# Two graph layers on one core: heavy groups interleaved with light ones, degrees counted in the first layer, bias set by ScalarE, counts products spread over the gather stage

### What is the reference?

```python
dst = jnp.minimum((6250 * uniform((100000,)) ** 2.0).astype(int32), 49999)   # then sorted; src is random
...
support = x @ weight
msgs = edge_weight[:, None] * support[dst]            # layer 0 gathers by dst
l0 = segment_sum(msgs, src, 6250) + bias              # and sums by src
x = layernorm(x + l0)
...
agg = segment_sum(x[src], dst, n)                     # layer 1 gathers by src, sums by dst
deg = segment_sum(ones, dst, n)
h_neigh = agg / maximum(deg, 1.0)[:, None]
l1 = relu(x @ W_self.T + h_neigh @ W_neigh.T + b)
x = layernorm(x + l1)
```

### Which lines change?

- Six heavy groups run alone; then 15 light groups are run behind heavy ones (behind heavy 8, 11, 14, and behind each from 15 on). From the seventh heavy group on, all `hit` products share one PSUM bank, so each waits for the addition of the one before. The number of accumulators in use grows from one to four (from messages 2, 8 and 20 on). Support blocks and weight products start behind light group 15. ScalarE and TensorE follow the same order.
- The degrees are counted in layer 0: VectorE makes a one-hot matrix of blocks (`hot`, 4 x 49 columns) per light group, and TensorE multiplies `near` by it into one bank for all groups. In return the two mix banks become one. In the gather stage the bf16 cast, the count products and the two small additions per group are gone.
- ScalarE fills `agg` with bias times degree, all 49 blocks before the first addition; VectorE waits for all of them. GpSimd's zeroing and the bias product of each block are gone.
- The W_self product of a block is added to `agg`, times the degree, at an even pace of 24 light groups for 7 blocks, apart from the finishing of the block, which loads its x1 rows a second time. Block 0 is finished near the end, the others when their last group is in.
- The counts products go one behind every third light group.

The core of the diff:

```diff
+ALONE = 6
+MIXED = 15
+FIRST = (2, 8, 20)
...
-XIN = 3
+XIN = 2
...
-        psum_mix = banks[GROUP:GROUP + SEL]
+        psum_mix = banks[GROUP]
+        psum_near = banks[5]
...
-            return k % ACCS
+            known = 1 + sum(k >= first for first in FIRST)
+            return k % known
 
...
+        def lights_behind(h):
+
+            return 1 if h >= HEAVY - 12 or h >= ALONE and (h - ALONE) % 3 == 2 else 0
+
+        def light_behind(h):
+
+            return sum(lights_behind(i) for i in range(h)) if lights_behind(h) else None
+
...
+        def bank_of_hit(k):
+
+            return banks[k % GROUP] if k < ALONE * GROUP else psum_sup
 
         def sup_after(g):
 
-            s = EARLY + g // EVERY
-            return s if g % EVERY == 0 and s < BLOCKS else None
+            s = EARLY + (g - MIXED) // EVERY
+            return s if g >= MIXED and (g - MIXED) % EVERY == 0 and s < BLOCKS else None
...
-        HEAVY_IN = (BLOCKS + 1) // 2
+        HEAVY_IN = 3 * BLOCKS
 
         def end_of(b):
 
             G = 0
             while G * G * BLOCKS < (b + 1) * GROUPS * GROUPS:
                 G += 1
-            return max(G + LAG, HEAVY + HEAVY_IN + 3 + 3 * b)
+            return G + LAG if b else HEAVY + 152
 
...
+        FINAL = sorted(range(BLOCKS), key=end_of)
+
+        def own_at(b):
+
+            return 24 * b // 7
+
+        def owns(g):
+            return [b for b in range(BLOCKS) if own_at(b) == g]
+
+        def heavy_at(g):
+
+            return g // 3 if g % 3 == 1 and g // 3 < BLOCKS else None
...
+            def load_own(b):
+                if b >= XIN:
+                    sp.wait_ge(own_transposed, b - XIN + 1)
+                sp.dma_start(xin[:, b % XIN, :], x1_dram[b * P:(b + 1) * P, :]).then_inc(xin_ready[b % XIN], 16)
+
+            def load_res(b):
+                p = FINAL.index(b)
+                if p >= XIN:
+                    sp.wait_ge(n1.y_ready, p - XIN + 1)
+                sp.dma_start(xres[:, p % XIN, :], x1_dram[b * P:(b + 1) * P, :]).then_inc(res_ready[p % XIN], 16)
+
             with sp.If(is_late == 0):
...
+                for g in range(-3, LIGHT):
+                    for b in owns(g + 3):
+                        load_own(b)
+                    h = heavy_at(g + 3)
+                    if h is not None:
+                        if h % 7 == 0:
+                            if h:
+                                sp.wait_ge(heavy_summed, h)
+                            sp.dma_start(count_in.rearrange("p a n -> p (a n)"), count_dram[:, h * P:(h + 7) * P]).then_inc(count_in_ready, 16)
+                        if h >= 2:
+                            sp.wait_ge(heavy_summed, h - 1)
+                        sp.dma_start(z_in[:, h % 2, :], z_dram[h * P:(h + 1) * P, :]).then_inc(z_in_ready[h % 2], 16)
+                    for b in ending(g + HEAVY + 3):
+                        if b not in TAIL:
+                            load_res(b)
+                for b in TAIL:
+                    load_res(b)
...
-            nc.gpsimd.memset(agg[:], 0.0).then_inc(agg_zero, 1)
...
+            def begin(b):
+                nc.scalar.activation(agg[:, b, :], bias_rows[:], ACT.Copy, scale=dmax[:, b:b + 1]).then_inc(agg_begun, 1)
+
...
             with act.If(is_late == 0):
+                act.wait_ge(degrees, 4)
+                for b in range(BLOCKS):
+                    begin(b)
                 for g in range(LIGHT):
...
-                    nc.scalar.copy(sel_b[:, g % SEL, :, :], sel[:, g % SEL, :, :]).then_inc(counts_ready, 1)
...
+                    for b in owns(g - 1):
+                        own_turn(b)
...
+                nc.vector.tensor_tensor(hot[:, q, :, :], blk_col[:].rearrange("p (o m) -> p o m", o=1).broadcast_to([P, GROUP, BLOCKS]),
+                                        dst_b[:, G * GROUP:(G + 1) * GROUP].rearrange("p (c o) -> p c o", o=1).broadcast_to([P, GROUP, BLOCKS]),
+                                        ALU.is_equal).then_inc(hot_ready, 1)
...
+                hits(0)
+                for h in range(HEAVY):
+                    if h + 1 < HEAVY:
+                        hits(h + 1)
+                    collect(h)
+                    if h == ALONE - 1:
+                        light(0)
+                    if lights_behind(h):
+                        light(light_behind(h) + 1)
+                for g in range(MIXED + 1, LIGHT):
+                    light(g)
+                    if g == MIXED + 1:
                         nc.vector.tensor_reduce(count_sum, counts.rearrange("p h n -> p n h"), AX.X, ALU.add).then_inc(count_summed, 1)
+                dve.wait_ge(near_counted, LIGHT)
+                dve.wait_ge(deg_out, 1)
+                nc.vector.tensor_copy(dmax[:, 0:BLOCKS], psum_near[:, 0:BLOCKS]).then_inc(degrees, 1)
+                dve.wait_ge(degrees, 1)
+                nc.vector.tensor_tensor(dmax[:, 0:1], dmax[:, 0:1], first_deg[:], ALU.add).then_inc(degrees, 1)
+                dve.wait_ge(degrees, 2)
+                nc.vector.tensor_scalar(dmax[:, 0:BLOCKS], dmax[:, 0:BLOCKS], 1.0, None, ALU.max).then_inc(degrees, 1)
+                dve.wait_ge(degrees, 3)
+                nc.vector.reciprocal(rdeg[:, 0:BLOCKS], dmax[:, 0:BLOCKS]).then_inc(degrees, 1)
...
+            def own_add(b):
+                dve.wait_ge(own_projected, b + 1)
+                nc.vector.scalar_tensor_tensor(agg[:, b, :], psum_y[b % 2][:], dmax[:, b:b + 1], agg[:, b, :],
+                                               ALU.mult, ALU.add).then_inc(own_added, 1)
+
             def final(b):
-                q = b % 2
-                dve.wait_ge(xin_ready[b % XIN], 16 * (b // XIN + 1))
-                nc.vector.tensor_scalar(deg[:, b:b + 1], deg[:, b:b + 1], 1.0, None, ALU.max).then_inc(deg1_ready, 1)
-                dve.wait_ge(deg1_ready, b + 1)
-                nc.vector.reciprocal(rdeg[:, b:b + 1], deg[:, b:b + 1]).then_inc(rdeg_ready, 1)
-                dve.wait_ge(rdeg_ready, b + 1)
-                dve.wait_ge(own_projected, b + 1)
-                if b >= 2:
-                    dve.wait_ge(n1.normed, b - 1)
-                nc.vector.scalar_tensor_tensor(y1[:, q, :], agg[:, b, :], rdeg[:, b:b + 1], psum_y[q][:],
-                                               ALU.mult, ALU.add).then_inc(own_added, 1)
-                dve.wait_ge(own_added, b + 1)
-                nc.vector.scalar_tensor_tensor(y1[:, q, :], y1[:, q, :], 0.0, xin[:, b % XIN, :],
-                                               ALU.max, ALU.add).then_inc(n1.y_ready, 1)
-                moments(n1, b, q, y1)
+                p = FINAL.index(b)
+                q = p % 2
+                if p >= 2:
+                    dve.wait_ge(n1.normed, p - 1)
+                nc.vector.tensor_scalar(y1[:, q, :], agg[:, b, :], rdeg[:, b:b + 1], 0.0, ALU.mult, ALU.max).then_inc(relu_ready, 1)
+                dve.wait_ge(relu_ready, p + 1)
+                dve.wait_ge(res_ready[p % XIN], 16 * (p // XIN + 1))
+                nc.vector.tensor_tensor(y1[:, q, :], y1[:, q, :], xres[:, p % XIN, :], ALU.add).then_inc(n1.y_ready, 1)
+                moments(n1, p, q, y1)
 
             with dve.If(is_late == 0):
+                dve.wait_ge(agg_begun, BLOCKS)
...
-                        nc.vector.scalar_tensor_tensor(deg[:, bass.ds(at, 1)], psum_deg[q][:, 0:1], m,
-                                                       deg[:, bass.ds(at, 1)], ALU.mult, ALU.add)
...
+                if k >= ALONE * GROUP:
+                    pe.wait_ge(hit_added, k)
+                elif h:
                     pe.wait_ge(hit_added, k - GROUP + 1)
-                nc.tensor.matmul(psum_hit[c][:, 0:2 * BLOCKS * SPAN], hit_row[:, h % SEL, c, :], hit_col[:, h % SEL, c, :],
+                nc.tensor.matmul(bank_of_hit(k)[:, 0:2 * BLOCKS * SPAN], hit_row[:, h % SEL, c, :], hit_col[:, h % SEL, c, :],
...
+                if G >= 1:
+                    pe.wait_ge(mix_ready, G)
                 for c in range(GROUP):
-                    last = nc.tensor.matmul(psum_mix[q][:, c * P:(c + 1) * P], near[:, q, c, :], same[:, q, c, :],
+                    last = nc.tensor.matmul(psum_mix[:, c * P:(c + 1) * P], near[:, q, c, :], same[:, q, c, :],
                                             start=True, stop=True)
                 last.then_inc(mix_summed, 1)
+                pe.wait_ge(hot_ready, G + 1)
+                for c in range(GROUP):
+                    last = nc.tensor.matmul(psum_near[:, 0:BLOCKS], near[:, q, c, :], hot[:, q, c, :],
+                                            start=G + c == 0, stop=G == LIGHT - 1 and c == GROUP - 1)
+                last.then_inc(near_counted, 1)
...
+                for h in range(HEAVY):
+                    for c in range(GROUP):
+                        hit(h, c)
+                    if h == ALONE - 1:
+                        spread(0)
+                        mix_group(0)
+                        spread(1)
+                        pe.wait_ge(hit_added, ALONE * GROUP)
```

(122 more changed lines are left out.)

121 lines of the change are left out of this document (52 added, 69 removed).

### What does the profiler show before the change?

The page is one execution under the profiler, slowest core; times in us unless marked ns, Lnnn a source line. Parts: engine busy times, 40 slices in busy tenths (PEclk is TensorE's granted clock), DMA queues, the critical chain, the costliest instruction groups (busy, mean ns, idle before and its releaser), DMA issues. The chain is left out here.

```text
span 2758.8 us, 31881 instructions
## 1 busy us (share of the span) xinstructions
PE 2340.2 (85%) x8168; PEld 1136.1 (41%) x8168; DVE 1541.7 (56%) x4578; ACT 966.1 (35%) x1748; POOL 1780.3 (65%) x1362
## 2 busy tenths in 40 slices
PE   6658898899898888877776599878999999999997
PEld 2224444444444444443342244333444444444443
DVE  7676555554555555555553688432455555666664
ACT  1224555554555544444444244300111111222221
POOL 1006888888887888888888300165677777777772
PEclk9999999999999999999998799998999999999999
DMA  9948999999999999999999999776777777777773
GB/s 343 400 156 131 169 164 168 165 169 161 166 164 162 164 146 140 141 148 136 141 140 136 325 397 403 277 259 225 239 233 223 225 225 227 229 235 235 231 232 104
DMA packets 265883, 574.85 MB, mean 208 GB/s; under 512 B 31629, under 2 KB 31866, under 8 KB 265566
## 3 DMA queue, kind: packets, MB, share of 16 engines
q0 software_dynamic: 151424, 354.51, 68.0%
q1 hardware_dynamic: 78222, 151.08, 15.2%
q10 hardware_dynamic: 36048, 67.12, 6.8%
HBM read 301.20 MB, written 284.23 MB: 212 GB/s over the span
## 5 line engine op out<-in xcount | busy, mean ns | idle before, releaser
L553 POOL DMA_INDIRECT acc<-room x676 | 1071.8, 1586 | 438.6 <-ACT room L699 233.7
L597 POOL DMA_INDIRECT room<-z_dram,idx_all x676 | 675.3, 999 | 487.8 <-issue 423.8
L1208 PE MATMUL bank<-room 128*128 128x512 f32 x1352 | 699.2, 641 | 7.4 <-ACT room L699 7.3
L1305 PE MATMUL bank<-room,sel 128*128 128x512 f32 x1352 | 626.9, 609 | 35.2 <-ACT room L793 24.8
L699 ACT ACTIVATE room<-bank 128x512 f32<-128x512 f32 x676 | 396.9, 595 | 546.4 <-DMA acc<-room 521.0
L985 DVE SCALAR_TENSOR_TENSOR room<-agg,in_hi,room 128x512 f32<-128x512 f32 x169 | 127.2, 752 | 589.9 <-ACT room L654 588.0
L1305 PEld LDWEIGHTS bank<-room,sel 128*128 128x128 f32 x1352 | 255.9, 195 | 337.3 <-issue 299.9
L793 ACT CAST room<-sel 128x512 bf16<-128x512 f32 x169 | 104.3, 617 | 779.3 <-DVE sel L1074 776.7
L1200 PE MATMUL bank<-room 128*128 128x128 f32 x1352 | 201.6, 296 | 195.5 <-issue 180.8
L1208 PEld LDWEIGHTS bank<-room 128*128 128x128 f32 x1352 | 245.8, 204 | 196.4 <-issue 146.3
L1200 PEld LDWEIGHTS bank<-room 128*128 128x128 f32 x1352 | 180.7, 203 | 301.5 <-issue 301.2
(11 more groups left out here) (150 smaller groups left out, 2141.7 us busy)
## 6 DMA issues: line engine op xcount, KB each, us to landing
room<-acc SPq DMA_DIRECT2D x196, 256.0 KB, 5.5
acc<-agg SPq DMA_DIRECT2D x3, 12800.0 KB, 74.8
acc<-in_x ACTq DMA_DIRECT2D x1, 12544.0 KB, 66.0
first_dram<-agg ACTq DMA_DIRECT2D x49, 256.0 KB, 4.7
room<-first_dram SPq DMA_DIRECT2D x49, 256.0 KB, 6.6
x_dram<-room ACTq DMA_DIRECT2D x49, 256.0 KB, 5.4
z_dram<-room ACTq DMA_DIRECT2D x49, 256.0 KB, 5.6
room<-z_dram SPq DMA_DIRECT2D x49, 256.0 KB, 4.1
```

The source lines that it names most:

```text
L553: nc.gpsimd.indirect_dma_start(acc_tensors[acc_of(k)], bass.IndirectOffsetOnAxis(to_all[:, HC + k:HC + k + 1].bitcast(U32), axis=0), msg[: ...
L597: nc.gpsimd.indirect_dma_start(gathered[:, slot, :], None, z_dram, bass.IndirectOffsetOnAxis(idx_all[:, k:k + 1].bitcast(U32), axis=0),).t ...
L1208: nc.tensor.matmul(psum_msg[c][:], mix[:, q, c * P:(c + 1) * P], win[:, q, :], start=True, stop=True).then_inc(msg_summed, 1)
L1305: nc.tensor.matmul(psum_sum[q][:], sel[:, q, c, :], gathered[:, slots + c, :], start=c == 0, stop=c == GROUP - 1)
```

### What were the times without the change?

| stretch (us) | what runs | PE busy | GpSimd busy | VectorE busy | ScalarE busy | DMA share | clock |
|---|---|---|---|---|---|---|---|
| 100-140 | heavy groups, accumulators being filled | 24.56 | 0 | 23.24 | 9.03 | 1.04 | 0.96 |
| 140-180 | heavy groups | 26.07 | 0 | 29.04 | 12.04 | 0.45 | 1.00 |
| 180-220 | end of heavy, first light group | 20.68 | 2.37 (2) | 33.06 | 7.82 | 0.20 | 0.79 |
| 260-600 | light groups, with support and weight products | 306.23 | 280.64 (178) | 178.64 | 173.11 | 1.05 | 0.95 |
| 600-1000 | the same | 353.13 | 323.87 (205) | 206.60 | 199.58 | 1.04 | 0.95 |
| 1000-1400 | light groups | 323.47 | 330.82 (209) | 211.33 | 189.39 | 1.03 | 0.93 |
| 1700-1800 | end of the middle stage, start of gathers | 84.42 | 17.62 (19) | 57.65 | 36.14 | 0.83 | 0.95 |
| 1800-1850 | gathers, counts products | 40.14 | 31.25 (32) | 14.81 | 4.32 | 0.78 | 0.90 |
| 1850-2200 | gather stage | 315.36 | 243.05 (247) | 171.91 | 52.84 | 0.75 | 0.96 |
| 2200-2700 | gather stage | 489.31 | 373.98 (372) | 302.49 | 104.09 | 0.77 | 0.99 |
| 2700-2759 | tail | 40.41 | 9.40 (9) | 26.82 | 9.99 | 0.26 | 0.88 |

### Faster or slower?

Run time went up by 2.4%.

The changed kernel takes 2832.04 us (median of four, 2829.41 to 2834.67), the kernel before 2764.93 us in the same comparison: a ratio of 1.024, 95% interval 1.0222 to 1.0258. It is 67 us slower.

A forecast was written before the change was run, and what follows sets the result against it. It took TensorE, with GpSimd close behind, to bound the gather stage, GpSimd setting the pace after the change, and scatters to pace layer 0's light groups: 2764 - 70 - 15 + 30 = about 2710 us, range 2650 to 2770.

The forecast's parts named there:

- the interleaved stage as a gain of 10 to 20 us: Layer 0, fifteen light groups moved among heavy ones: the fifteenth was to end only 10 to 20 us earlier; 15 counted.
- a pair of a heavy and a light group: Interleaved stage of layer 0: one pair was to take about 12 us, with VectorE's matching on top of the products.
- a heavy product with its addition: Interleaved stage: 0.54 us plus 0.59 plus the handover, about 1.3 us, in place of about 1.2.
- the degree products: Light groups of layer 0: eight short passes, about 0.9 us, more on TensorE per group; charged 30 us.
- the gather stage: From the gathers to the kernel's end: a net gain of some 70 us.
- even counts products and GpSimd's pace of 5.13 us a group: Gather stage: GpSimd sets the pace at 1.28 us a gather, early groups gaining most; together about 65 us gained.
- the tail: After the last gathers: two blocks' own products go, about 20 us gained.
- the fills of `agg`: Before the first addition: 49 ScalarE fills at about 0.7 us, 35 us, of which four buffered gathered groups hide 20.
- The rival named for the other side: Degree products make TensorE bound all light groups, 90 us, mixed stage gaining nothing: about 2785 us; chance of slower 0.11.

### Why the forecast of 2710 us was wrong

**The measured outcome: 2832 us, 67 us slower. In the stage that interleaves heavy and light groups the heavy products share one PSUM bank, and each engine's fixed order makes every group wait for a chain through the others: fifteen light groups are through 137 us later than before.** With all heavy groups run first, and the support blocks started with the light groups again, the kernel took 2697 us. The interleaving alone turns a gain of 67 us into a loss of 67.

**Failed step: the interleaved stage as a gain of 10 to 20 us.** The prediction let a pair of a heavy and a light group take about 12 us, and let a heavy product with its addition take about 1.3 us. The trace of the changed kernel has 20.5 us a pair and, for heavy groups with no light one behind them, 2.5 us a product. Two things were missed.

- *The shared bank.* The prediction saw that each product waits for the addition before it, and added 0.54 us of product, 0.59 us of addition and a little hand-over. But 0.54 us is the mean of one pass, and a product has two: the row of the kernel before has 147 passes, 66.2 us, for 76 additions, 0.87 us a product. In the changed kernel the additions of a heavy group are 1.8 us apart at full clock, about 0.6 us of addition and 1.2 us of waiting for TensorE, where four banks had 1.3 us in all. And the clock did not stay full: TensorE's granted clock was 0.54 to 0.59 (100 to 220 us of the changed kernel, near the 1.2 GHz level), where it was 0.96 to 1.00 before from 100 to 180 us, and the spacing became 2.5 us. With the heavy groups first but in one bank from the seventh on, the clock was 0.50 for as long as they shared it and the kernel took 2789 us, 92 us more than with four banks. The Trainium skill, "TensorE: Matmul & The Clock Gate", Part 1, says that "the default state is throttled, and activity releases the throttle"; the trace agrees: from 140 to 180 us TensorE made 32 passes at 0.50 with one bank, 60 at 0.96 with four.
- *The order on each engine.* The prediction added VectorE's matching to a pair and let the others run beside it. Each engine in fact finishes its part of one kind of group before it starts the next: ScalarE weighed the heavy group (multiplied its one-hot columns by the edge weights) behind the light group's evictions, VectorE matched the light group (built its one-hot matrices) behind the heavy additions, TensorE waited for both. With the match moved ahead of the additions the kernel took 2770 us, 62 less; with the weighing moved ahead of the evictions 2795 us, 37 less; with two banks alone 2771 us, 61 less. With all three it took 2680 us, and a pair took 10.9 us, less than a heavy and a light group one after the other (5.3 us by the 108 additions from 50.2 to 193.3 us of the kernel before, and 7.7 us). That last kernel and the one with two banks alone leave the counts of the first sixteen light groups out of the degrees, to free the second bank, so their times show the cause and are not those of a complete kernel; the last one also makes the degree products of fifteen groups later. The Trainium skill, "PSUM — Partial Sum Buffer", section "Engine vs sequencer instructions", calls the queues of ScalarE and VectorE strictly first in, first out; the trace agrees: in the changed kernel the match starts 0.48 us after the last heavy addition has started (310.64 against 310.16 us), though the last product that it waits for had ended at 300 us.

**Mis-sized, right way: the degree products.** They were charged 30 us, because TensorE was busy for 353 of 400 us. From the 65th scatter to the last the changed kernel takes 1185.9 us in place of 1180.5: 5 us, and over all the runs with these products it is from 2 us less to 11 us more. TensorE is busy for 383 of 400 us, but GpSimd's scatter sets the pace: with its issue it takes 1.88 us of the 1.94 that a message takes, and the eight short passes fill waits. The 17.5 us from the 61st scatter to the 65th, 7.4 before, are no cost of theirs: VectorE's 10.80 us sum of the counts table stands there ahead of the next match, where the kernel before had it ahead of its first scatter.

**Right in kind, 12 us too small: the gather stage.** It was to give 70 us: 65 from even counts products and GpSimd's pace of 5.13 us a group, 20 from the tail, less 15 for the fills of `agg`. From the first gather to the end it gives 82 us. A group takes 5.06 us in the steady part, less than the 5.13 that was called the least, as a gather now takes 0.96 us and not 0.99. From the last gather to the end are 20 us, not 47, so the tail gives 27. The 49 fills take 30.11 us, not 35, and GpSimd's seventeenth gather waits for them and the first sum:

```profile
1930.04 30.11 ACT L851 ACTIVATE agg<-bias_rows,dmax 128x512 f32<-128x512 f32 x49 [2.68 <-DMA z_dram<-room]
```

```profile
1930.89 1.01 POOL L654 DMA_INDIRECT room<-z_dram,idx_all  x1 [255.71 <-issue]
...
1949.73 0.95 POOL L654 DMA_INDIRECT room<-z_dram,idx_all  x1 [0.30 <-issue]
1967.79 0.95 POOL L654 DMA_INDIRECT room<-z_dram,idx_all  x1 [17.11 <-PE bank L1441]
```

The first line is ScalarE's fills, the others are GpSimd's first, sixteenth and seventeenth gather: 17.11 us of waiting are left of the 30.

**The rival named for the other side failed too.** It gave 2785 us by a TensorE bound of 154 light groups at 0.6 us each; they lost less than 0.1 us each. The loss came from the stage that the forecast had priced as a small gain and the rival as nothing.

### What carries over to other kernels?

Price an interleaving by the loop that closes through all engines, not by the sum or the maximum of the busy times: write down, for one round, what each in-order engine does first, and follow the waits once around. Work for the next group (its weights, its match) goes ahead of whatever waits for another engine. Before the mean of a row is taken for the time of a step, divide the row's count by the steps: here it was two passes to a product. Where two kinds of work must share PSUM, leave two banks to a product whose result is added at once: with one, the hand-over is paid at every step, and here TensorE's clock was halved as well.

### What was not expected of the hardware?

- A strict alternation of one product (two passes of 392 columns) and one addition held the granted clock at 0.50, the 1.2 GHz level, until the heavy groups were through near 290 us, though TensorE's rows show it busy for 26 of each 40 us. The clock was 1.00 up to 78 us; TensorE then sat idle for 4.32 us before the first product in the shared bank (79.25 us), and the clock was 0.50 from 80 us on. At the full clock the same alternation runs at 1.8 us, at half at 2.5 us.
- Eight more passes per light group, 30 us more of TensorE busy time in 400 us, cost only 2 scatters of 205.
- With the heavy groups first, the first 60 scatters took 133.0 us, against 116.0 in the kernel before. The number of accumulators grows there from one to four, and the second and third scatter, which go to the same one as the first, wait 3.95 and 4.26 us for it: 8 of the 17 us. That was in no forecast; it was not tried by itself, and the rest is not explained.
